# A Mamba block on one core: fourth decay buffer in SBUF and whole scans, one buffer for the shifted convolution input, channel-major partition order, prologue and opening reordered

**Trace summary.** The page is one execution under the profiler, slowest core; times in us unless marked ns, Lnnn a source line. Parts: engine busy times, 40 slices in busy tenths (PEclk is TensorE's granted clock), DMA queues, the critical chain, the costliest instruction groups (busy, mean ns, idle before and its releaser), DMA issues.

```text
span 3532.8 us, 63707 instructions
## 1 busy us (share of the span) xinstructions
PE 2993.7 (85%) x19444; PEld 1921.4 (54%) x19444; DVE 3356.6 (95%) x2589; ACT 2914.5 (82%) x6446; POOL 3305.0 (94%) x1667
## 2 busy tenths in 40 slices
PE   7678888888888888888888888888888888889877
PEld 3345555555555555555555555555555555555545
DVE  0699999999999999999999999999999999999997
ACT  4788888888888888888888888888888888878775
POOL 0699999999999999999999999999999999999996
PEclk8789999999999999999999999999999999999988
DMA  8655556555556555555555556555555555555532
GB/s 248 173 164 172 180 167 177 173 170 173 180 167 177 172 172 173 179 167 176 178 166 173 180 167 176 173 173 172 179 167 176 174 171 173 180 155 172 159 117 72
DMA packets 277564, 601.38 MB, mean 170 GB/s; under 512 B 27025, under 2 KB 93841, under 8 KB 277234
## 3 DMA queue, kind: packets, MB, share of 16 engines
q1 hardware_dynamic: 277234, 597.27, 56.4%
HBM read 477.89 MB, written 119.28 MB: 169 GB/s over the span
## 4 chain that ended last, share of the span: by engine, by line
POOL 41%; issue 37%; DVE 14%; PE 3%; ACT 2%; DMA 1%; SPq 1%; POOLq 1%; DVEq 0%; ACTq 0%
POOL h L1191 27%; POOL dbu L1200 7%; DVE h L1061 5%; POOL dbu_third L1209 4%; POOL dtx L1216 4%; DVE ps_dbu L1042 3%; DVE h L1092 3%; DVE h L1080 2%; POOLq L250 1%; DMA xsh<-xs_rows 1%; DVE h L1077 1%; ACT dec L843 0%; PE ps_sum L558 0%; PE ps_zo L570 0%; PE ps_in L501 0%
## 5 line engine op out<-in xcount | busy, mean ns | idle before, releaser
L1191 POOL TENSOR_TENSOR h<-h,c_bc 128x1024 f32<-128x1024 f32 x1022 | 2403.5, 2361 | 91.2 <-DVE h L1061 76.4
L843 ACT ACTIVATE dec<-rep,a_neg 128x256 f32<-128x256 f32 x2816 | 1192.9, 495 | 215.7 <-DVE h L1061 213.0
L1061 DVE TENSOR_TENSOR_SCAN h<-dec,ps_dbu 128x1024 f32<-128x1024 f32 x512 | 1168.9, 2283 | 13.3
L558 PE MATMUL ps_sum<-h,fold 128*32 128x256 f32 x8192 | 689.1, 410 | 472.9 <-POOL h L1191 467.8
L1042 DVE TENSOR_TENSOR ps_dbu<-rep,ps_b 128x1024 f32<-128x1024 f32 (+1 forms) x768 | 875.6, 1140 | 30.2 <-DMA rep<-dtx_rows 3.8
L872 ACT ACTIVATE ps_dbu<-rep,a_neg 128x256 f32<-128x256 f32 x1024 | 446.1, 468 | 241.5 <-DVE h L1080 209.8
L538 PE MATMUL ps_zo<-xz,w_in 128*128 128x256 f32 x2048 | 641.7, 468 | 1.7 <-issue 1.6
L558 PEld LDWEIGHTS ps_sum<-h,fold 128*32 128x32 f32 x8192 | 164.8, 110 | 860.7 <-POOL h L1191 733.3
L1200 POOL TENSOR_TENSOR dbu<-rep,b_bc 128x1024 f32<-128x1024 f32 x256 | 604.8, 2363 | 3.4 <-DMA b_bc<-bc_rows 3.4
L1092 DVE TENSOR_TENSOR_SCAN h<-ps_dbu,dbu 128x512 f32<-128x512 f32 x512 | 593.4, 1200 | 3.4 <-ACT ps_dbu L872 2.8
L538 PEld LDWEIGHTS ps_zo<-xz,w_in 128*128 128x128 f32 x2048 | 457.1, 235 | 187.1 <-issue 115.0
(11 more groups left out here) (130 smaller groups left out, 2631.7 us busy)
## 6 DMA issues: line engine op xcount, KB each, us to landing
rep<-dtx_rows SPq DMA_DIRECT2D x512, 512.0 KB, 4.6
dtx_rows<-dtx SPq DMA_DIRECT2D x512, 128.0 KB
xs_rows<-xs SPq DMA_DIRECT2D x128, 262.0 KB, 2.3
xsh<-xs_rows SPq DMA_DIRECT2D x128, 262.0 KB, 3.4
xsh<-xs_rows SPq DMA_DIRECT2D x128, 261.5 KB, 4.3
xsh<-xs_rows SPq DMA_DIRECT2D x128, 261.0 KB, 5.1
xsh<-xs_rows SPq DMA_DIRECT2D x128, 260.5 KB, 5.8
x_ln<-x SPq DMA_DIRECT2D x32, 512.0 KB, 5.9
```

Of the source, the lines that this page charges most:

```text
L558: last = nc.tensor.matmul(ps_y[j * CB:(j + 1) * CB, a * T:(a + 1) * T], fold[:, :], h[:, i % NH, j, :], start=False, stop=(n == QN - 1))
L843: last = nc.scalar.activation(dec[:, n, j, :], rep[:, k, 0, j, :], ACT.Exp, scale=a_neg[:, 2 * m + k, j, n:n + 1])
L1061: v.tensor_tensor_scan(h[:, n, :, :].rearrange("p c t -> p (c t)"), dec[:, n, :, :].rearrange("p c t -> p (c t)"), ps_dbu[:, :], 0.0, ALU. ...
L1191: nc.gpsimd.tensor_tensor(hb, hb, c_bc[:, par, n, :][:, None, :].to_broadcast([P, NB, T]), ALU.mult).then_inc(s_hc, 1)
```

**Starting point.**

| | before |
|---|---|
| median of three executions (lowest to highest) | 3533.83 us (3533.72 to 3535.92) |
| the profiled execution, its own time | 3534.6 us |
| its span in the trace | 3532.8 us |
| VectorE (DVE) busy | 3356.6 us, 95% |
| GpSimd (POOL) busy | 3305.0 us, 94% |
| TensorE (PE) busy | 2993.7 us, 85% |
| ScalarE (ACT) busy | 2914.5 us, 82% |
| 16 DMA engines, program's queue | 56.4% of their span |

**Task.**

```python
shift, scale, gate = split(silu(c) @ ada_w.T + ada_b, 3)
xn = layernorm(x, ln_g, ln_b) * (1 + scale) + shift
x_in, z = split(xn @ in_proj_w.T, 2)
u = silu(causal depthwise conv(x_in, 4 taps) + conv_b)
dt_r, B, C = split(u @ x_proj_w.T, [64, 80])
dt = softplus(dt_r @ dt_proj_w.T + dt_proj_b)
A = -exp(A_log)
for t in range(128):                       # per channel d and state n
    h = h * exp(dt_t * A) + (dt_t * u_t) * B_t
    y_t = sum over n of h * C_t
y = (y + u * D_param) * silu(z)
out = x + gate * (y @ out_proj_w.T)
```

**Patch.** The decays of all four state indices get buffers in SBUF. So the scans of n = 3 read decays and input term from SBUF, as the second half of the n = 2 scan of k = 1 does, and all but this scan are one instruction of 1024 elements. The shifted convolution input has one buffer instead of two; in the first two groups every second load uses part of another tensor. Channels are permuted on the host, so that dt and dt u are stored in one transfer where there were two. In the prologue the small loads are issued after the second of eight weight loads, the z half of w_in and w_out later; ScalarE's opening is in another order.

```diff
-        xsh = sb("xsh", [P, 2, Q, 2, BG, HALO + S])
+        xsh = sb("xsh", [P, Q, 2, BG, HALO + S])
-        dec = sb("dec", [P, ND, NB, T])
+        dec = sb("dec", [P, QN, NB, T])
...
-                for a in (0, 1):
-                    eng.dma_start(dtx_dram[m, w, a].rearrange("i j t -> j i t"),
-                                  dtx[:, w, a * T:(a + 1) * T]).then_inc(s_dts, 16)
+                eng.dma_start(dtx_dram[m, w].rearrange("a i j t -> (i j) a t"),
+                              dtx[:, w, :].rearrange("p (a t) -> p a t", a=2)).then_inc(s_dts, 16)
...
             for k in range(KC):
                 eng.dma_start(ada_w[k], ada_wt[k]).then_inc(s_ada[k], 16)
                 if k == 1:
                     load_x(0)
-            for dst, src in small:
-                eng.dma_start(dst, src).then_inc(s_small, 16)
+                    for dst, src in small:
+                        eng.dma_start(dst, src).then_inc(s_small, 16)
...
-                for j in range(NB // 2 if k == 1 and n == QN - 2 else NB):
+                for j in range(NB):
                     last = nc.scalar.activation(dec[:, n, j, :], rep[:, k, 0, j, :], ACT.Exp,
                                                 scale=a_neg[:, 2 * m + k, j, n:n + 1])
-                last.then_inc(s_dec, 1)
+                last.then_inc(s_dec_last if n == QN - 1 else s_dec, 1)
...
-            def scan_third(g, par, m, k, half):
...
-                if k == 1 and half == 1:
-                    need(dve, s_dbu_third, NP * g + m + 1)
-                    need(dve, s_dec_third, NP * g + m + 1)
-                    v.tensor_tensor_scan(states, in_bank, dbu_third[:, :, :].rearrange("p c t -> p (c t)"), 0.0,
-                                         ALU.mult, ALU.add).then_inc(s_scan, 1)
...
+            def scan_third(g, par, m):
+
+                s = NC * g + 2 * m + 1
                 n = QN - 2
+                half = NB // 2
+                scan_waits(s, n)
+                v.tensor_tensor_scan(h[:, n, 0:half, :].rearrange("p c t -> p (c t)"),
+                                     dec[:, n, 0:half, :].rearrange("p c t -> p (c t)"), ps_dbu[:, 0:half * T], 0.0,
+                                     ALU.mult, ALU.add)
+                need(dve, s_dbu_third, NP * g + m + 1)
+                v.tensor_tensor_scan(h[:, n, half:NB, :].rearrange("p c t -> p (c t)"),
+                                     dec[:, n, half:NB, :].rearrange("p c t -> p (c t)"),
+                                     dbu_third[:, :, :].rearrange("p c t -> p (c t)"), 0.0,
+                                     ALU.mult, ALU.add).then_inc(s_scan, 1)
+
+            def scan_last(g, par, m, k):
+
+                s = NC * g + 2 * m + k
                 n = QN - 1
...
+                need(dve, s_y, QN * s + n - NH + 1)
+                need(dve, s_dbu_last, s + 1)
+                need(dve, s_dec_last, s + 1)
+                v.tensor_tensor_scan(h[:, n, :, :].rearrange("p c t -> p (c t)"),
+                                     dec[:, n, :, :].rearrange("p c t -> p (c t)"),
+                                     dbu[:, :, :].rearrange("p c t -> p (c t)"), 0.0,
+                                     ALU.mult, ALU.add).then_inc(s_scan, 1)
...
-                    item(g, par, m, 0, scan_third, k, 0)
-                    item(g, par, m, 0, scan_third, k, 1)
-                    item(g, par, m, 0, scan_last, k, 0)
-                    item(g, par, m, 0, scan_last, k, 1)
+                    if k == 0:
+                        item(g, par, m, 0, scan_unit, k, 2)
+                    else:
+                        item(g, par, m, 0, scan_third)
+                    item(g, par, m, 0, scan_last, k)
```

More of the change, by code:

```diff
@@ L35, in mamba_block @@
 def mamba_block(nc, x, c_t, ln_g, ln_b, ada_wt, ada_b_col, in_wt, conv_w, conv_b, xproj_wt, dt_wt,
-                dt_b, a_log, d_param, out_wt, eye, eye_blocks, eye_taps, b_pick, out):
+                dt_b, a_log, d_param, out_wt, eye, eye_order, eye_blocks, eye_taps, b_pick, out):
     F32 = mybir.dt.float32
@@ L149, in mamba_block, with shifted, lent @@
         ada_w = [flat[:, j * 3 * D:(j + 1) * 3 * D]
-                 for flat in (h[:, :, :, :].rearrange("p a c t -> p (a c t)"),
+                 for flat in (yz[:, :, :, :].rearrange("p a c t -> p (a c t)"),
+                              h[:, :, :, :].rearrange("p a c t -> p (a c t)"),
                               dec[:, :, :, :].rearrange("p a c t -> p (a c t)"),
-                              u[:, :, :, :].rearrange("p a c t -> p (a c t)"),
-                              yz[:, :, :, :].rearrange("p a c t -> p (a c t)"))
+                              u[:, :, :, :].rearrange("p a c t -> p (a c t)"))
                  for j in range(flat.shape[1] // (3 * D))][0:KC]
+        xsh_lent = yz[:, :, :, :].rearrange("p a c t -> p (a c t)")[:, 2 * NC * T - Q * ROW:].rearrange(
+            "p (q a b t) -> p q a b t", q=Q, a=2, b=BG)
+        def shifted(g, m):
+            return xsh_lent if lent(g, m) else xsh
+        def lent(g, m):
+            return isinstance(g, int) and g <= 1 and m % 2 == 1
         rep_flat = rep[:, :, :, :, :].rearrange("p a c w t -> p (a c w t)")
@@ L223, in mamba_block @@
         s_dec = sem("decay_ready")
-        s_dec_third = sem("second_half_of_third_decay_ready")
-        s_dec_last = sem("half_of_last_decay_ready")
+        s_dec_last = sem("last_decay_ready")
         s_dbu = sem("input_term_ready")
@@ L229, in mamba_block @@
         s_scan = sem("states_ready")
-        s_scan_half = sem("first_half_of_third_states_ready")
         s_hc = sem("weighted_states_ready")
@@ L339, in spread @@
                 if w == 0:
-                    need(eng, s_dts, 64 * (NP * g + m + 1))
-                    need(eng, s_dec_last, 2 * s - 2)
+                    need(eng, s_dts, 32 * (NP * g + m + 1))
+                    need(eng, s_dec_last, s - 1)
                 else:
@@ L357, in load_shifted @@
                 M = NP * g + m
-                need(eng, s_cv, M - 1)
+                need(eng, s_cv, M - 1 if isinstance(M, int) and M <= 2 * NP else M)
                 need(eng, s_xst[m % 2], 16 * (NP // 2 * g + m // 2 + 1))
                 for j in range(TAPS):
-                    copy = xsh[j * CB:(j + 1) * CB, m % 2, :, :, :, :].rearrange("p q a b t -> p q (a b t)")
+                    copy = shifted(g, m)[j * CB:(j + 1) * CB, :, :, :, :].rearrange("p q a b t -> p q (a b t)")
                     eng.dma_start(copy[:, :, 0:ROW - j],
@@ L366, in _ @@
             small = [(ident[:, :], eye), (a_neg[:, :, :], a_log), (cw[:, :, :], conv_w), (eye4[:, :], eye_taps), (cb[:, :], conv_b),
-                     (dpar[:, :], d_param), (lng[:, :], ln_g), (lnb[:, :], ln_b), (adb[:, :], ada_b_col)]
+                     (dpar[:, :], d_param), (dbu[:, 0, 0:P], eye_order), (lng[:, :], ln_g), (lnb[:, :], ln_b), (adb[:, :], ada_b_col)]
             assert len(small) == SMALL
@@ L382, in _ @@
             eng.dma_start(w_dt[RB:RB + 1, :], dt_b).then_inc(s_late, 16)
-            eng.dma_start(w_in[:, :, DI:2 * DI], in_rows[:, :, DI:2 * DI]).then_inc(s_win[1], 16)
-            eng.dma_start(w_out[:, :, :], out_wt.rearrange("(k p) e -> p k e", p=P)).then_inc(s_wout, 16)
             def step(g, par, m):
@@ L387, in step @@
                     load_residual(g, par)
+                item(g, par, m, 1, spread, 0, 0)
                 if opens(g, m):
                     load_shifted(1, 1, 2)
-                item(g, par, m, 1, spread, 0, 0)
                 item(g, par, m, 1, spread, 0, 1)
@@ L406, in step @@
                     store_out(g - 2, par)
+                if begins(g) and m == 1:
+                    eng.dma_start(w_out[:, :, :], out_wt.rearrange("(k p) e -> p k e", p=P)).then_inc(s_wout, 16)
             def fill():
                 load_x(1)
+                eng.dma_start(w_in[:, :, DI:2 * DI], in_rows[:, :, DI:2 * DI]).then_inc(s_win[1], 16)
                 store_conv_input(0, 0, 0)
@@ L490, in convolve @@
                             ps_cv[q * CB:(q + 1) * CB, a * T:(a + 1) * T].rearrange("p (b t) -> p b t", b=BG),
-                            taps[:, 2 * m + a, q, :], xsh[:, m % 2, q, a, :, 0:S], start=True, stop=True)
+                            taps[:, 2 * m + a, q, :], shifted(g, m)[:, q, a, :, 0:S], start=True, stop=True)
                 last.then_inc(s_cv, 1)
@@ L663, in step @@
                     convolve(1, 1, 1)
-                    convolve(1, 1, 2)
-                item(g, par, m, 2, dt_proj)
+                else:
+                    item(g, par, m, 2, dt_proj)
                 if exists(g - 1):
@@ L677, in step @@
                 item(g, par, m, 0, sum_states, 5)
+                if opens(g, m):
+                    convolve(1, 1, 2)
+                    dt_proj(0, 0, 2)
                 if exists(g - 1):
@@ L861, in apply_gate @@
                                          scale=mod_col(gate_t, m, g, b)).then_inc(s_og, 1)
[L863 to L874, removed]
```

(75 more changed lines are left out.)

**Forecast.** VectorE and GpSimd were taken to bound the kernel together. With 3.1 us a step added to GpSimd's 25.8, 128 steps of 28.9 us plus 141 us outside them minus 5 for the prologue made 3835 us, between 3480 and 4190.

**Effect.** Slower: a run takes 14.5% more time than it did.

The changed kernel takes 4049.01 us (median of four executions; 4047.65 to 4050.05) against 3534.09 us: 1.1455 times the time before, with a 95% interval of 1.1437 to 1.1474. It is 515 us slower.

What follows compares the result with a forecast made beforehand.

Steps and rivals of the forecast that it cites:

- a sharing, 3.1 us a step: Scans with two SBUF inputs: likeliest case, second input needed only 0.54 of the time, step 28.9 us, 3835 us.
- GpSimd's idle time: GpSimd's step: 0.7 us of slack beside 25.8 us busy, none of it left in the forecast step of 28.9 us.
- the prologue: Opening of the kernel: reordering saves at most some of TensorE's 8.75 us wait, taken as 5 us.
- The rival of whole exclusion: VectorE's two-SBUF-input scans and GpSimd exclude each other for whole instructions: step 31.6 us, about 4185 us; chance 0.35.
- the time when the two do not disturb each other: VectorE's scans and GpSimd: step falls some 0.3 us to 26.2, where GpSimd's 25.8 stops it; 3490 us.
- The whole scans: VectorE: three pairs of half scans (1208 or 1200 ns each) become whole scans of 2283 ns, saving 0.37 us a step.
- the convolution buffer and the merged stores: Single convolution buffer and merged stores: they have a step of slack, so nothing is counted for them.

**Why the prediction was right in its direction and wrong in the size.**

**The main cause.** The 515 us come from three scans a step that read both inputs from SBUF while GpSimd reads SBUF nearly all the time: VectorE and GpSimd then take turns by whole instructions, and GpSimd, busy 30.2 of each 30.75 us, has no time to spare for it. With only the scans' second input taken from PSUM, VectorE's other source here, the changed kernel took 3494.08 us instead of 4049.01 us, and GpSimd was busy 558.5 us less, with the same instructions. The kernel before had kept one input of every scan in PSUM; given one half scan of 1.2 us a step with both in SBUF and nothing else, it became 55 us slower.

**The step that was wrong: a sharing, 3.1 us a step.** The prediction took as its likeliest case that the scan needs its second input only 0.54 of the time, since a scan takes 2283 ns and a plain product 1229 ns, and so got 28.9 us a step and 3835 us. The trace shows no sharing. The second to come waits: a state product begun during a scan takes up to 4374 ns, 2013 ns above its median of 2361, and a scan begun during a product takes, for example, 2.80 us instead of 2.26. All 254 state products that begin inside such a whole scan are held, and none of the other 768. Measured, GpSimd's work grew by 558.5 / 128 = 4.36 us a step, against 3.1 forecast; that is 161 us over the kernel.

The Trainium skill (SBUF — State Buffer, SBUF: two separate sides) states that the pair of SBUF ports which VectorE and GpSimd share is an exclusive lock, not a split of bandwidth, and that the first one keeps it for its whole instruction, also when VectorE's instruction has two SBUF inputs and GpSimd's reads SBUF. This trace agrees that it is no split, with the 2013 ns beside it.

**A term put at nothing: GpSimd's idle time.** The forecast added the 3.1 us to GpSimd's busy 25.8 us, as if its slack of 0.7 us would vanish. Of a step of 30.75 us GpSimd is busy 30.23, so 0.52 us are left idle, 67 us over the kernel; most of it, 51.1 us, is time in which GpSimd waits for the states of the half scan. With both terms, less some 10 us that the prologue gave beyond its forecast, the time of 4049 us comes out 214 us above 3835. It lies inside the range of 3480 to 4190 us because the range ran from one rival to the other, not because the likeliest case held.

**The rival of whole exclusion was right in kind, and too high.** The prediction gave it a chance of 0.35, and 4185 us: it added all 5.77 us of these scans to GpSimd's step. That sum has it that nothing of the two overlaps and that every scan meets a product in full. In the trace the longest wait of a state product is 2.01 us behind a scan of 2.26 us, and the product dt u, at a median of 2.18 us, waits 0.90 us behind a half scan of 1.20: 2 x 2.01 + 0.90 = 4.9 us a step if every scan is met in full. The 4.36 us measured are less still, mainly because 46 of the 128 products dt u are not held, 0.3 us a step. In 43 of these steps dt u begins first and the half scan waits for it; GpSimd then stands idle some 1.16 us until the half scan's states are there.

**Right in the number, partly by luck: the time when the two do not disturb each other.** For that case the prediction gave 3490 us; with these scans' second input in PSUM it was 3494 us. Yet two terms of it were mis-sized and made up for each other. The whole scans were to save 0.37 us a step, of which some 0.3 were counted, 38 us in all; whole scans, with the new place and order of the decays, saved 26 us, the difference between 3520.05 us (the change with the decays and scans of before) and 3494.08 us. The mean durations of the half scans had misled: 512 half scans of 1200 ns would be 614 us, but their line says 593.4 us busy, because one begins before the record of the one ahead ends. From the busy sums of all scans, 2369.7 us with half scans and 2348.7 us with whole ones, the saving is 21 us, 0.16 us a step. The prologue was counted at 5 us, out of a wait of 8.75 us, and gave about 15: the change with the old decays and scans is 15 us faster than the kernel before, and in it GpSimd's first input term begins 12.2 us earlier. The first product dt u begins 8.8 us earlier (78.54 instead of 87.30 us), and a wait of 3.35 us for B's rows behind it is gone, which the prediction had not counted.

**Right: the convolution buffer and the merged stores count for nothing.** The kernel with them, the prologue and the old scans took 3520.05 us, 15 us less than before. From GpSimd's first input term to the end it takes 3427.3 us and the kernel before 3428.7, so they cost nothing that can be seen.

**What the change did to VectorE's place.** In the changed kernel VectorE lost 148 us in the whole scans with two SBUF inputs and 98 us in the half scan (726.6 and 250.6 us busy, against 578.9 and 153.0 with PSUM), more than the whole scans saved; but this is not what sets the time. GpSimd is busy 30.2 us of a step of 30.75 and VectorE 28.1, while before VectorE was the fuller of the two, 26.1 against 25.8 us of 26.5; and the chain of waits is 63% GpSimd and 1% VectorE.

**What to carry to other kernels.**

Where VectorE and GpSimd are both nearly full, look at VectorE's long instructions for where their two tensor inputs lie. With both in SBUF, the fp32 scans here took turns with GpSimd's products of two SBUF tensors, and GpSimd's step of 30.75 us came close to the sum of its own 25.8 us and 5.77 us of such scans. No run shows this for other instructions. Keeping one input of every scan in PSUM, as the kernel before does, costs 26 us in half scans and waits and saves 555: with the old decays and scans the changed kernel took 3520.05 us instead of 4049.01, 529 us less. Such a wait stands in no column of idle time; look for a group whose mean rises while its minimum and its code stay.

**What the runs showed of the hardware.**

- A scan that takes about twice as long as a plain product (2283 against 1229 ns for 1024 elements) leaves GpSimd no gaps: the turns go by whole instructions. All 254 state products and all 82 products dt u that begin inside a scan with two SBUF inputs are held, by up to 2.01 and some 0.90 us. That a slow reader would let the other through was the expectation; it held in no run.
- A scan with two SBUF inputs that begins when GpSimd runs no product takes 2.26 us, as with one input in PSUM: two reads of SBUF cost nothing by themselves.
- The waits are recorded as busy time on both engines. The changed kernel's page shows GpSimd 95% busy, where it was 94% before, and the whole scans with two SBUF inputs, which hold 254 state products, are named at none of GpSimd's idle times; 558.5 us of GpSimd's busy time are waits.
- Measured from the 3494.08 us without such scans, the loss was 0.75 of their time at 5.77 us a step and 0.76 at 4.57 us. With one half scan of 1.2 us a step in the kernel before it was 55 of 154 us, 0.36; why it is less there is not shown.
